# Two Fourier layers: four mixing steps in one PSUM bank, one pick for the four

### What is the reference?

```python
def _L0_conv_ref(x, conv, skip_kernel, skip_bias):       # 16 x 16 modes
    w = conv[0] + 1j * conv[1]
    x_ft_trunc = jnp.fft.rfftn(x, axes=(-3, -2))[..., :16, :16, :]
    out_trunc = jnp.einsum('bxyi,xyio->bxyo', x_ft_trunc, w)
    out_ft = out_ft.at[..., :16, :16, :].set(out_trunc)
    return jnp.fft.irfftn(out_ft, s=spatial, axes=(-3, -2)) + x @ skip_kernel + skip_bias

def _L1_conv_ref(x, fw1, fw2, W, b):                     # 2 x 32 x 32 modes
    a = (rfft2 of x / scale_fwd)[:, :, :32, :32]
    blk1 = _complex_matmul_2d(a, fw1)                    # 'bixy,ioxy->boxy'
    blk2 = _complex_matmul_2d(a, fw2)
    out_ft[:, :, :32, :32], out_ft[:, :, 256 - 32:, :32] = blk1, blk2
    out = irfft2(out_ft) / scale_bwd
    return relu(out @ W + b + out)

x = x + _L0_conv_ref(_gn(x), conv, skip_kernel, skip_bias)
x = x + _L1_conv_ref(_gn(x), fw1, fw2, W, b)
```

### What was edited?

Four steps now share a bank. The 8 stationary columns of step s of a batch stand in columns 8s to 8s+7 of a 32-column block that is zero elsewhere, and the four matmuls of a quarter accumulate, so the four steps' results lie in 32 rows of each quarter, none overwritten. The blocks are filled by GpSimd, one copy per step, in `padded` (a new tile, cleared once in `norms`). One mask product, one reduction and one transpose follow each fourth step, and ScalarE takes the result in four copies. `picked` becomes one buffer, lent from the weights of layer 0's skip. The first columns move from steps 4 and 5 to 6, 7 and 8, and the units start at step 8 in place of 6. The copies of `copy_again` on GpSimd stand behind the last pad.

The diff, without the lines that only pass `padded` on and declare a semaphore and `picked`:

```diff
@@ -38,6 +38,7 @@
 STEPS = 2 * K1
+BATCH = 4
 FW_CHUNKS = 2 * STEPS
@@ -454,6 +455,8 @@
             pool.wait_ge(cleared, 1)
+            nc.gpsimd.memset(padded[:, :, :, :], 0.0).then_inc(cleared, 1)
+            pool.wait_ge(cleared, 2)
             pool.wait_ge(modes_split, 1)
@@ -845,8 +849,8 @@
         PLANES_0 = 3
-        FIRST_COLUMNS = {4: range(GROUPS_0 // 2), 5: range(GROUPS_0 // 2, GROUPS_0)}
-        START = 6
+        FIRST_COLUMNS = {6: range(0, 3), 7: range(3, 6), 8: range(6, 8)}
+        START = 8
@@ -887,10 +891,21 @@
         @block.gpsimd
         def _(pool):
-
+            def pad(n):
+                if n >= BATCH:
+                    pool.wait_ge(ring_used, CONV_CHUNKS + 2 * (n - BATCH + 1))
+                x, yh, s = XS[n // 2], n % 2, n % BATCH
+                nc.gpsimd.tensor_copy(padded[:, s, :, 8 * s:8 * (s + 1)],
+                                      mixed_in[:, x % 2, x // 2, 16 * yh:16 * (yh + 1), :].rearrange("p (j e) g -> p j (e g)", j=4)
+                                      ).then_inc(padded_ready, 1)
+
+            for n in range(BATCH):
+                pad(n)
             pool.wait_ge(ring_used, CONV_CHUNKS + len(FW_SHARED))
             nc.gpsimd.memset(planes[:, :, D0_AT + ROWS_0:], 0.0).then_inc(pad_cleared, 1)
             pool.wait_ge(pad_cleared, 1)
+            for n in range(BATCH, 2 * BATCH):
+                pad(n)
             for n, (half, sign) in enumerate(((top, 1.0), (bottom, -1.0))):
                 nc.gpsimd.tensor_tensor(V[half, 0, :], V[half, 0, :], w["eye_twice"][half, :], ALU.add).then_inc(V_ready, 1)
@@ -903,6 +918,8 @@
             nc.gpsimd.memset(T[0][top, 2, :], 0.0).then_inc(V_ready, 1)
+            for n in range(2 * BATCH, STEPS):
+                pad(n)
@@ -960,17 +977,18 @@
                     split(0)
                 for u in units[:1]:
                     next_unit(u)
-                if 1 <= step <= STEPS:
-
-                    n = step - 1
-                    g, _, places = group_of(n)
-                    act.wait_ge(T_ready, n + 1)
-                    if g >= 2:
-                        act.wait_ge(project_ready, g - 1)
-                    for half, i in zip((top, bottom), places):
-                        nc.scalar.activation(
-                            T[g % 2][half, i, n % 2 * K1:(n % 2 + 1) * K1].rearrange("p (j e) -> p j e", e=8),
-                            ps_T[half, 0:P].rearrange("p (j e) -> p j e", e=32)[:, :, 0:8], ACT.Copy).then_inc(T_taken, 1)
+                if step % BATCH == 0 and step:
+
+                    act.wait_ge(T_ready, step // BATCH)
+                    for k in range(BATCH // 2):
+                        g, _, places = group_of(step - BATCH + 2 * k)
+                        if g >= 2 and k == 0:
+                            act.wait_ge(project_ready, g - 1)
+                        for half, i in zip((top, bottom), places):
+                            nc.scalar.activation(
+                                T[g % 2][half, i, :].rearrange("p (h j e) -> p h j e", h=2, e=8),
+                                ps_T[half, 0:P].rearrange("p (j k h e) -> p k h j e", k=BATCH // 2, h=2, e=8)[:, k], ACT.Copy
+                                ).then_inc(T_taken, 1)
                 if step in project_at:
                     g = project_at[step]
                     n = len(GROUP_KS[g])
@@ -1007,13 +1025,13 @@
             def pick(n):
-                dve.wait_ge(ring_used, CONV_CHUNKS + 2 * (n + 1))
+                dve.wait_ge(ring_used, CONV_CHUNKS + 2 * BATCH * (n + 1))
                 nc.vector.tensor_tensor(ps_mix[n % 2][:, :, :], ps_mix[n % 2][:, :, :],
                                         w["mask"][:, :].unsqueeze(2).to_broadcast([P, 4, 2 * C]), ALU.mult).then_inc(mix_masked, 1)
                 dve.wait_ge(mix_masked, n + 1)
-                if n >= 2:
-                    dve.wait_ge(T_ready, n - 1)
-                nc.vector.tensor_reduce(picked[n % 2][:, :], ps_mix[n % 2][:, :, :].rearrange("p e o -> p o e"), AX.X, ALU.add
+                if n >= 1:
+                    dve.wait_ge(T_ready, n)
+                nc.vector.tensor_reduce(picked[:, :], ps_mix[n % 2][:, :, :].rearrange("p e o -> p o e"), AX.X, ALU.add
                                         ).then_inc(mix_picked, 1)
             def next_unit(u):
@@ -1030,8 +1048,8 @@
                     next_unit(u)
-                if step < STEPS:
-                    pick(step)
+                if step < STEPS and step % BATCH == BATCH - 1:
+                    pick(step // BATCH)
                 if step == PLANES_0:
@@ -1107,18 +1125,17 @@
                 last.then_inc(turn_ready, 1)
             def mix_modes(n):
-                if n >= 2:
-                    pe.wait_ge(mix_picked, n - 1)
-                x, yh = XS[n // 2], n % 2
+                k, s = divmod(n, BATCH)
+                if s == 0 and k >= 2:
+                    pe.wait_ge(mix_picked, k - 1)
+                pe.wait_ge(padded_ready, n + 1)
                 for jj in range(2):
                     weights, landed, count = fw_chunk(2 * n + jj, shared, ring, conv_landed, ring_landed)
                     pe.wait_ge(landed, count)
                     for j in range(2 * jj, 2 * jj + 2):
-                        y = yh * 16 + 4 * j
-                        last = nc.tensor.matmul(ps_mix[n % 2][32 * j:32 * j + 8, :, :].rearrange("p e o -> p (e o)"),
-                                                mixed_in[:, x % 2, x // 2, y:y + 4, :].rearrange("p e g -> p (e g)"),
-                                                weights[:, j % 2 * 512:(j % 2 + 1) * 512], start=True, stop=True,
-                                                tile_position=(0, 32 * j))
+                        last = nc.tensor.matmul(ps_mix[k % 2][32 * j:32 * (j + 1), :, :].rearrange("p e o -> p (e o)"),
+                                                padded[:, s, j, :], weights[:, j % 2 * 512:(j % 2 + 1) * 512],
+                                                start=(s == 0), stop=(s == BATCH - 1), tile_position=(0, 32 * j))
                     last.then_inc(ring_used, 1)
             def wave_0(u):
@@ -1144,12 +1161,12 @@
             def turn_modes(n):
                 pe.wait_ge(mix_picked, n + 1)
                 if n >= 1:
-                    pe.wait_ge(T_taken, 2 * n)
-                nc.tensor.transpose(ps_T[:, 0:P], picked[n % 2][:, :], w["eye"][:, :]).then_inc(T_ready, 1)
+                    pe.wait_ge(T_taken, BATCH * n)
+                nc.tensor.transpose(ps_T[:, 0:P], picked[:, :], w["eye"][:, :]).then_inc(T_ready, 1)
             def project(g):
-                pe.wait_ge(T_taken, 2 * (ends_at[g] + 1))
+                pe.wait_ge(T_taken, ends_at[g] + 1)
                 if g == 0:
                     pe.wait_ge(V_ready, 7)
                 else:
@@ -1193,8 +1210,8 @@
                     mix_modes(step)
-                if 1 <= step <= STEPS:
-                    turn_modes(step - 1)
+                if step % BATCH == 0 and step:
+                    turn_modes(step // BATCH - 1)
                 if step == PLANES_0:
@@ -1427,11 +1444,12 @@
     t["pair_mean"] = (((c[:, None] % C // 2) == (c[None, :] % C) // 2) * 0.25).astype(np.float32)
-    t["mask"] = (c[:, None] % 32 // 2 == np.arange(4)[None, :]).astype(np.float32)
+    t["mask"] = (c[:, None] % 8 // 2 == np.arange(4)[None, :]).astype(np.float32)
+    first_rows = (c[:, None] % 32 // 2 == np.arange(4)[None, :]).astype(np.float32)
     t["skip_scale"] = 1 / 16 / MODES_SCALE * np.where((c[:, None] >= C) & (np.arange(2)[None, :] == 0), -1, 1)
     t["skip_scale"] = t["skip_scale"].astype(np.float32)
-    t["mask_0"] = t["mask"] * np.where((c[:, None] < 2) & (np.arange(4)[None, :] == 0), 0.5, 1.0).astype(np.float32)
+    t["mask_0"] = first_rows * np.where((c[:, None] < 2) & (np.arange(4)[None, :] == 0), 0.5, 1.0).astype(np.float32)
     return t
@@ -1499,11 +1517,12 @@
+            padded = stream.sb("padded", [P, BATCH, 4, 8 * BATCH])
```

More of the change, by code:

```diff
@@ L343, in turned_unit, with norms @@
     return image[:, :, :, :].rearrange("p hh (v e) c -> p v hh (e c)", e=2)[:, 2 * u:2 * u + 2]
-def norms(nc, image, modes, gram, apply, S, shared, conv_landed, mixed_in, ps_mix, ring, ring_landed, ring_used, conv, fw,
+def norms(nc, image, modes, gram, apply, S, padded, shared, conv_landed, mixed_in, ps_mix, ring, ring_landed, ring_used, conv, fw,
           late_constants, w):
@@ L745, with mix @@
 GROUPS_0 = C // GC
-def mix(nc, image, modes, apply, S, shared, conv_landed, planes, mixed_in, ps_mix, ring, ring_landed, ring_used, conv, fw, w):
+def mix(nc, image, modes, apply, S, padded, shared, conv_landed, planes, mixed_in, ps_mix, ring, ring_landed, ring_used, conv, fw, w):
     D1 = planes[:, :, 0:P].rearrange("p c k -> p k c")
@@ L754, in mix @@
         x_turned = [m.sb(f"x_turned{i}", [P, 2, 4 * P], F16) for i in range(2)]
-        picked = [m.sb(f"picked{i}", [P, 2 * C]) for i in range(2)]
+        picked = w["skip"].rearrange("p d c -> p (d c)")
```

(5 more changed lines are left out.)

### What did one profiled run look like?

How to read it: one execution, slowest core, us unless ns; L and a number is a source line. 1 busy time by engine, 2 the same in 40 slices (tenths; PEclk the granted TensorE clock), 3 DMA queues, 4 the chain that set the end, 5 groups by cost and what they waited for, 6 DMA issues and landing times. The chain is left out here.

```text
span 410.0 us, 8707 instructions; the slowest of 8 cores (402.7 to 410.0 us)
## 1 busy us (share of the span) xinstructions
PE 349.7 (85%) x3407; PEld 188.0 (46%) x3407; DVE 299.8 (73%) x506; ACT 218.2 (53%) x511; POOL 56.7 (14%) x65
## 2 busy tenths in 40 slices
PE   0778789989969779999999999999998994988890
PEld 0445458533353333444444444435443432877780
DVE  0589897256975988877786788887876764988982
ACT  2477784441354466565566466656645543655530
POOL 0033340020012000000000000000501001245550
PEclk9969999967867667888888889999999997999997
DMA  7999960499993556999999999999999960258987
GB/s 191 331 347 320 302 210 2 139 308 316 349 306 126 209 187 193 338 338 293 308 317 294 299 303 294 342 330 344 297 328 315 305 255 2 85 215 347 372 331 297
DMA packets 32904, 110.57 MB, mean 270 GB/s; under 512 B 3040, under 2 KB 5728, under 8 KB 32864
## 3 DMA queue, kind: packets, MB, share of 16 engines
q1 hardware_dynamic: 32576, 109.46, 80.3%
q10 hardware_dynamic: 288, 0.56, 0.5%
HBM read 93.23 MB, written 16.78 MB: 268 GB/s over the span
## 5 line engine op out<-in xcount | busy, mean ns | idle before, releaser
L1118 PE MATMUL ps_mix<-ring,shared 128*8 128x512 f32 x488 | 76.6, 662 | 0.7 <-DMA ring<-in_fw 0.3
L1142 PE MATMUL ps_y<-x_turned,apply 128*128 128x512 f16 x192 | 56.8, 408 | 4.4 <-ACT image L941 4.4
L1006 DVE TENSOR_TENSOR x_turned<-ps_turn,x_turned 128x512 f16<-128x512 f32 x56 | 38.7, 691 | 27.6 <-ACT x_turned L931 27.0
L215 DVE TENSOR_TENSOR parts<-image,parts 128x512 f16<-128x512 f32 (+1 forms) x58 | 42.3, 795 | 19.2 <-ACT parts L182 19.1
L1011 DVE TENSOR_TENSOR ps_mix<-ps_mix,late_constants 128x512 f32<-128x512 f32 x64 | 44.3, 692 | 9.1 <-PE ps_mix L1118 8.7
L941 ACT ACTIVATE image<-ps_y 128x512 f32<-128x512 f32 x64 | 38.5, 601 | 20.9 <-PE ps_y L1130 20.7
L255 PE MATMUL row_ps<-parts,dft_constants 128*64 128x512 f16 (+1 forms) x216 | 28.6, 393 | 21.6 <-DVE parts L215 21.5
L182 ACT ACTIVATE parts<-image 128x512 f16<-128x512 f32 (+1 forms) x72 | 35.2, 570 | 21.2 <-DMA image<-in_x 21.2
L1016 DVE TENSOR_REDUCE picked<-ps_mix 128x128 f32<-128x512 f32 x64 | 44.3, 692 | 2.2
L971 ACT ACTIVATE modes<-ps_T 64x32 f32<-64x32 f32 x128 | 24.3, 190 | 27.6 <-PE ps_T L1148 26.0
L1148 PEld LDWEIGHTS ps_T<-constants,picked 128*128 128x128 f32 x64 | 9.1, 142 | 65.0 <-issue 40.9
(11 more groups left out here) (161 smaller groups left out, 516.2 us busy)
## 6 DMA issues: line engine op xcount, KB each, us to landing
ring<-in_fw SPq DMA_DIRECT2D x122, 512.0 KB, 7.2
out_y<-image SPq DMA_DIRECT2D x14, 1024.0 KB, 6.3
image<-in_x SPq DMA_DIRECT2D x12, 1024.0 KB, 22.9
shared<-in_conv SPq DMA_DIRECT2D x9, 512.0 KB, 10.7
ring<-in_conv SPq DMA_DIRECT2D x7, 512.0 KB, 11.9
shared<-in_fw SPq DMA_DIRECT2D x6, 512.0 KB, 12.3
image<-in_x SPq DMA_DIRECT2D x8, 256.0 KB, 9.0
image<-in_x SPq DMA_DIRECT2D x4, 512.0 KB, 14.8
```

What stands on the lines that cost most here:

```text
L215: nc.vector.tensor_tensor(v[:, :, C:2 * C], quad(t, i), v[:, :, 0:C], ALU.subtract).then_inc(low, 1)
L1006: nc.vector.tensor_tensor(part_of(u, 1), turned_of(u), part_of(u, 0), ALU.subtract).then_inc(turn_split, 1)
L1118: last = nc.tensor.matmul(ps_mix[n % 2][32 * j:32 * j + 8, :, :].rearrange("p e o -> p (e o)"), mixed_in[:, x % 2, x // 2, y:y + 4, :].rea ...
L1142: nc.tensor.matmul(ps_y[:, :], apply[:, q, :], x_turned[u % 2][:, p, :], start=(n == 0), stop=False)
```

### How long did it take before?

| what | value |
|---|---|
| time, median of 3 runs | 415.6 us (413.73 to 416.12) |
| the profiled execution's own time | 411.82 us |
| its span (slowest core) | 410.0 us (cores 402.7 to 410.0) |
| PE busy | 349.7 us (85%) |
| DVE busy | 299.8 us (73%) |
| ACT busy | 218.2 us (53%) |
| POOL busy | 56.7 us (14%) |
| HBM read | 93.23 MB |

### Faster or slower?

The kernel now needs 1.0% less time.

The changed kernel takes 410.74 us (median of 19 runs) against 415.37 us of the kernel before (19 runs beside it); the ratio is 0.9897, 95% interval 0.9862 to 0.9933. That is 4.6 us, where 12 us had been forecast. The profiled execution itself took 413.38 us with a span of 411.4 us, longer than the 411.82 us profiled before: its slowest core came into the changed stage at 132.9 us, the slowest core of before at 125.7 us. So the spans of the two pages can't be compared, only the stage, from the first mixing matmul to the first matmul of `waves`: its median over the eight cores is 218.4 us before and 216.5 us after.

A forecast was written before the change was run, and what follows sets the result against it. The prediction took weight transfers to set the pace late, and slow ring refilling early. It summed 11 us at the start and some 2 us in the middle, less about 1 us for GpSimd copies: 415.6 to 403.5 us, range 396 to 411.

The forecast's parts named there:

- the hole in the transfers: First 40 us of the stage: DMA moves 8.3 MB instead of 13.0; missing 4.8 MB are 14.6 us, 11 us taken.
- the late transfer rate: Late in the changed stage: 326 GB/s at a DMA share of 0.99, where transfers were said to set the pace.
- the ring: Seven chunk slots streaming 64 MB of second-layer weights; TensorE releases slots only after a mixing step, which needs an earlier pick.
- The middle: Stretch from 210 to 230 us, TensorE busy all 20 us; leaving out transposes should give some 2 us.
- the tail: The part behind the last mixing step, claimed to stay as it is.
- VectorE's relief: 48 of 64 picks removed, 66 us of VectorE work, most of it claimed to be off the path.
- The feared costs: Mixing matmuls a quarter slower than 658 ns, or TensorE waiting some 0.3 us a step for GpSimd: 422 us; slower 0.06.

### Why was the prediction right in direction and wrong in size?

**The direction was right**: faster was forecast at 0.87, and 410.74 us lies within the range of 396 to 411 us, at its very end. The forecast gain of 12 us was 2.6 times the 4.6 us that came, and most of it did not come by the way that the prediction named, so the direction was in part luck.

**The step that failed is the price of the hole in the transfers.** The prediction counted the megabytes that the DMA did not move in 40 us at the start of the stage, valued them at the late transfer rate (14.6 us; its own figures give 14.7) and took three quarters of that, 11 us. That would be right where transfers set the end. They don't here: with half of every weight chunk left out, the kernel gained only 6.8 us on cores of the same granted clock. TensorE stayed busy for all of the 20 us between 210 and 230 us, and for 19.29 of the 20 us from 270 to 290 us, where the prediction had taken a DMA share of 0.99 to mean that the transfers set the pace. The DMA's hole was for the most part the trace of a busy TensorE, which gives a slot back only when its list comes to the next mixing step. What could be won at the start was TensorE's idle time, and that was 5.7 us in the first 30 us of the stage on the slowest core, readable before the change from its busy time.

**Nor were the picks what TensorE waited for.** The prediction held the picks to be what kept the mixing steps, and with them the ring, from going on. In the trace before, 0.5 us of the 5.7 us are a wait for a pick; 3.2 us are waits for planes and column parts of VectorE, and 1.8 us for ScalarE's copy of a unit into the image. With four steps to a pick but the first steps in their old order, TensorE on cores of reduced clock still idled 5.0 to 5.9 us in these 30 us, as before the change (5.3 to 7.1 us).

**That idle time was moved, not removed.** In the changed kernel the same 30 us hold 5.3 us of it. The first eight mixing steps now run through with little waiting, but the first columns and the first units, pushed behind them, come in one piece at step 8, where TensorE waits 4.08 us for VectorE and runs on at a clock of 0.50. Letting VectorE take the column parts ahead of the splits cut this wait to 1.75 us and gave 1.7 us. The new order earned nothing by itself on the cores that set the time: with four steps to a pick but the old order the ratio to the kernel before was 0.9897, that of the whole change, and with the new order alone the cores were 3.0 us slower than before.

**Where the 4 us come from**: on the cores of reduced clock, which set the time, from TensorE's list being 48 transposes shorter. With 48 transposes of the unit matrix put back, which nobody waits for, a core of reduced clock took 411.6 us, the changed kernel 407.4 us and the kernel before 411.3 us: 4.2 us, the whole gain. With 65 us of idle work put back on VectorE it took 410.9 us. These 3.5 us do not come on top: they are about the 3.0 us that the new order cost where VectorE was not free. The reading that fits all of these runs is that the freed VectorE pays for the new order, and the transposes are the gain; no run put VectorE's work back with the old order, so that half is argued. The 64 copies that ScalarE lost have no run of their own, but with the transposes alone put back little is left for them.

**What the shorter list gave up again.** From one start to the next a transpose takes 0.18 us (151.36 to 151.54 us in TensorE's timeline), 8.6 us for 48, and 4.2 us were measured. The traces show what stands against it, and no run separates the parts: the eight matmuls of a mixing step take 0.02 us more, 1.3 us over 64 steps; TensorE's idle time from 50 us of the stage to the last mixing matmul rose from 3.3 to 5.3 us (medians over the cores), nearly all of it in waits for ScalarE's copies of units into the image (2.2 us in four waits on each core before, 3.9 to 4.3 us in seven to nine after); and the time from the last mixing matmul to the next stage rose from 8.6 to 9.2 us.

**The middle was mis-sized, and the tail was not quite as it was.** The prediction gave the missing transposes 2 us in the TensorE-bound stretch; they are worth 4.2 us over the stage. It said that most of VectorE's relief lies off the path, which held: 65 us are worth 3.5 us. It said that the tail stays; it grew by 0.6 us. Four copies of ScalarE stand there in place of two, but no run shows that they are the cause.

**The feared costs were small.** The single mixing matmul is no longer with 32 stationary columns than with 8 (617 against 658 ns median, 657 against 662 ns mean over the group), where a quarter more had been feared, and the step as a whole takes 1.26 in place of 1.24 us. A copy of GpSimd takes 208 ns; for these copies, taken at 1 us at the start, TensorE's loads waited 2.1 us in two waits and its matmuls 0.5 us in one, where 0.3 us of idle time had stood before the stage's first matmul. The load of the block grew from 88 to 109 ns. The Trainium skill, "TensorE: Matmul & The Clock Gate", section on LDWEIGHTS, puts a load at its columns divided by 1.2 in ns, which makes 24 more columns 20 ns by estimate. The trace agrees for the difference, 21 ns, and not for the whole load, which would be 27 ns for 32 columns and took 109 ns.

### What carries over to other kernels?

Idle time of a transfer queue is not a price: look first for the idle time of the engine whose list gives the buffers back, read from its timeline what each of its waits is for, and ask whether halving the bytes would help. When waits are taken out of the first steps, ask what now arrives in one piece behind them, and see that each engine takes that work in the order in which the next one wants it. Work that is off the path in the steady part can still be on it in the first steps, so both parts have to be priced. And when two parts of a change are put back one at a time, their prices need not add up to the gain: one part may only pay for what another costs.

### What had not been expected of the hardware

The granted clock splits the cores of one run. In one run of the changed kernel with VectorE's column parts taken ahead of its splits, the four cores of the first die had mean clocks of 0.885, 0.881, 0.961 and 0.939, and spans of 403.0, 406.3, 389.0 and 397.7 us. In the changed kernel, cores of reduced clock take 407.4 us and cores of full clock 391.0 us, four times the effect of the change. On the slowest core of the profiled changed kernel, one of the former, the granted clock is 0.81 in long stretches up to about 242 us, and 1.00 from there to the end of the mixing. The Trainium skill, "TensorE: Matmul & The Clock Gate", Part 1, tells of a limiter that takes a whole die to 13/16 of the clock, 81.2%, and holds it while the load lasts. The level agrees with the 0.81 of the rows; the reach does not, as the mean clocks within one die show, nor the hold, as the clock is back at 1.00 while TensorE is busy 19.45 of 20 us (270 to 290 us).

The same change is also worth different amounts at the two clocks: 6.4 us at full clock (397.4 to 391.0 us) and 3.9 us at the reduced one. At full clock 48 transposes put back cost 1.2 us, and 65 us of VectorE's work put back 5.7 us, though only two cores stand behind the last number; the batch with the old order of the first steps gains 1.0 us there (397.4 to 396.4 us), and the new order the other 5.4 us. So at full clock it is the order together with the free VectorE that wins. Which wait that removes is not shown, as no core of the profiled changed kernel had that clock.
